# Constants on GpSimd, a fourth room for tiles, w and v first on VectorE, and the last part in pairs of tiles

### What is the reference?

```python
xn = layernorm(x)                                   # x: (8, 2048, 2048), one batch for each core
q, k, v = xn @ Wq.T + bq, xn @ Wk.T + bk, xn @ Wv.T + bv
kv = cumsum((elu(k) + 1) * v, axis=tokens)
s = ((elu(q) + 1) * kv * SCALE) @ Wo.T + bo
z = fwht(xn * SU_ug) / 64                           # Walsh-Hadamard transform of 2048
u, g = z @ W_up.T * (Ws_up * 64), z @ W_gate.T * (Ws_gate * 64)    # 8192 columns each
h = fwht(silu(g) * u * SU_dp) / 64                  # transform of 8192
out = x + s * silu(h @ W_down.T * (Ws_dp * 64))
```

### What was edited?

The constants derived from the inputs move from VectorE (at tile 4 of the opening) to GpSimd (at its start). The late tiles of x take turns in four rooms, the fourth in the second weight buffer; the raw weights of job 0 are loaded after tile 10 in place of tile 5, and their sums and casts come later. VectorE makes the last sums of the first half ahead of two other groups, and in each quad does `v` right after `w`, ahead of the low part of z, the epilogue of tile 11 and a build; a scan goes from the epilogue to places in the next quad. ScalarE casts the first half of every odd job a quad later. In the last part, x, s and out lie in DRAM as blocks of a quad, and loads and stores move two tiles each; the last store is by single tiles.

```diff
-        xt += [(f16[:, 0:2048], f16[:, 2048:4096], stg[:, 0:2048])[i % 3] for i in range(9)]
+        xt += [(f16[:, 0:2048], f16[:, 2048:4096], stg[:, 0:2048], wring[1][:, 0:4096].bitcast(F32))[i % 4]
+               for i in range(9)]
...
 # sync: load_x, and the order of the opening
-                if i >= 10:
-                    wait_xn(e, i - 3)
+                if i >= 11:
+                    wait_xn(e, i - 4)
...
-                if i == 5:
+                if i == 10:
                     load_raw(0, 0)
                     load_raw(0, 1)
-                if i == 13:
+                if i == 12:
                     store_xr(0)
...
 # sync: the last part
-                for t, (p, o) in enumerate(FINAL):
+                for g in range(2):
                     if part(n - 2) == 3:
-                        e.wait_ge(s_po[n % 2][t].h, 16 * (fin(n - 2) // 2 + 1))
-                    e.dma_start(prev[n % 2][:, o:o + 512], acc_d[n % 16][:, o:o + 512]).then_inc(s_pt[n % 2][t].h, 16)
+                        e.wait_ge(s_po[n % 2][g].h, 16 * (fin(n - 2) // 2 + 1))
+                    c = slice(g * 1024, g * 1024 + 1024)
+                    e.dma_start(prev[n % 2][:, c], acc_d[n % 16][:, c]).then_inc(s_pt[n % 2][g].h, 16)
...
+            def load_fin(n, g):
+                c = slice(g * 1024, g * 1024 + 1024)
                 if fin(n) >= 1:
-                    e.wait_ge(s_fo.h, 4 * (fin(n) - 1) + t + 1)
+                    e.wait_ge(s_fo.h, 4 * (fin(n) - 1) + 2 * g + 2)
...
-                e.dma_start(xl[:, o:o + 512], place(xT_d, n, p)).then_inc(s_fl[t].h, 16)
-                e.dma_start(sl[:, o:o + 512], place(s_d, n, p)).then_inc(s_fl[t].h, 16)
+                e.dma_start(xl[:, c], xq_d[fin(n)][:, c]).then_inc(s_fl[g].h, 16)
+                e.dma_start(sl[:, c], s_d[fin(n)][:, c]).then_inc(s_fl[g].h, 16)
...
+            def store_out(n, g):
+                c = slice(g * 1024, g * 1024 + 1024)
+                e.wait_ge(s_fo.h, 4 * fin(n) + 2 * g + 2)
+                e.dma_start(out_d[fin(n)][:, c], prev[n % 2][:, c]).then_inc(s_po[n % 2][g].h, 16)
...
 # gpsimd: constants() at its start; opening
-                if i == 6:
+                if i == 10:
                     wsum(0, 0)
-                if i == 8:
+                if i == 13:
                     wsum(0, 1)
...
+            wait_xn(e, 14)
+            wsum(1, 0)
             sums0(6)
+            wsum(1, 1)
             sums0(7)
-            wsum(1, 0)
-            wsum(1, 1)
...
 # scalar
-                if i == 10:
+                if i == 12:
                     wcast(0, 0)
+                if i == 14:
                     wcast(0, 1)
...
                 if n % 4 == 0 and n >= 4:
+                    wcast(nxt - 1, 0)
                     wcast(nxt - 1, 1)
...
-                if n % 4 == 3:
-                    wcast(nxt + 1, 0)
...
 # vector: opening
-                if i == 4:
-                    constants()
                 if i % 2 == 0 and i >= 4:
                     sums0(i // 2 - 2)
+            for i in range(4):
+                sums0_last(0, i)
             sums0(6)
             sums0(7)
-            for i in range(4):
-                sums0_last(0, i)
...
 # vector: quad
                 s_w.inc(e.tensor_tensor(mw[n % 2], bank(n, 1)[:], mw[n % 2], op=ALU.add))
-                z_low(n, 1)
-                if n >= 1:
-                    epilogue(n - 1, 11)
-                build(n, 1)
                 e.wait_ge(s_mm.h, 7 * n + 3)
...
                 s_v.inc(e.tensor_tensor(vr[n % 2], bank(n, 2)[:], mw[n % 2], op=ALU.add))
+                z_low(n, 1)
+                if n >= 1:
+                    epilogue(n - 1, 11)
+                build(n, 1)
...
                 final(n - 1, 1)
+                scan(n - 1, 0)
                 build(n, 3)
...
+                scan(n - 1, 1)
                 epilogue(n, 21)
```

More of the change, by code:

```diff
@@ L124, in build_program @@
     x_d = nc.dram_tensor("x", [T, D], F32, kind="ExternalInput").ap()
-    xT_d = nc.dram_tensor("xT", [D, T], F32, kind="ExternalInput").ap()
+    xq_d = nc.dram_tensor("xq", [16, 128, 2048], F32, kind="ExternalInput").ap()
     wj_d = nc.dram_tensor("wj", [J_D, 2, 128, 2048], F32, kind="ExternalInput").ap()
@@ L129, in build_program @@
     mats_d = nc.dram_tensor("mats", [128, 512], BF16, kind="ExternalInput").ap()
-    out_d = nc.dram_tensor("out", [D, T], F32, kind="ExternalOutput").ap()
+    out_d = nc.dram_tensor("out", [16, 128, 2048], F32, kind="ExternalOutput").ap()
     xr_d = nc.dram_tensor("xr", [2, 2, 128, 4096], BF16, kind="Internal").ap()
@@ L136, in build_program @@
     ctx_d = nc.dram_tensor("ctx", [2, 2, 2, 128, 4096], BF16, kind="Internal").ap()
-    s_d = nc.dram_tensor("s", [D, T], BF16, kind="Internal").ap()
+    s_d = nc.dram_tensor("s", [16, 128, 2048], BF16, kind="Internal").ap()
     y_d = nc.dram_tensor("y", [2, 2, 128, 64 * 512], BF16, kind="Internal").ap()
@@ L200, in build_program @@
         ps_s = [gctx.enter_context(nc.psum_tensor(f"ps_s{i}", [128, 512], F32)) for i in range(2)]
-        s_con = sem("con"); s_der = sem("der_"); s_ldx = [sem(f"ldx{i}") for i in range(16)]
+        s_con = sem("con"); s_pc = sem("pc"); s_der = sem("der_"); s_ldx = [sem(f"ldx{i}") for i in range(16)]
         s_stat = sem("stat"); s_aggr = sem("aggr_"); s_vpe = sem("vpe"); s_sd = sem("sd"); s_rs = sem("rs")
@@ L222, in build_program @@
         s_wdc = sem("wdc"); s_wb = [sem("wb0"), sem("wb1")]; s_s2m = sem("s2m"); s_s2e = sem("s2e")
-        s_pl = [sem("pl0"), sem("pl1")]; s_pst = [sem("pst0"), sem("pst1")]; s_pt = [[sem(f"pt{i}{t}") for t in range(4)] for i in range(2)]; s_po = [[sem(f"po{i}{t}") for t in range(4)] for i in range(2)]; s_pa = sem("pa")
-        s_fl = [sem(f"fl{t}") for t in range(4)]; s_g = sem("g"); s_gm = sem("gm"); s_fo = sem("fo")
+        s_pl = [sem("pl0"), sem("pl1")]; s_pst = [sem("pst0"), sem("pst1")]; s_pt = [[sem(f"pt{i}{t}") for t in range(2)] for i in range(2)]; s_po = [[sem(f"po{i}{t}") for t in range(2)] for i in range(2)]; s_pa = sem("pa")
+        s_fl = [sem(f"fl{t}") for t in range(2)]; s_g = sem("g"); s_gm = sem("gm"); s_fo = sem("fo")
         PACC = {n: i for i, n in enumerate(m for m in range(2 * J_D, NQ) if part(m) > 0)}
@@ L240, in build_program @@
         PLACE = {12: 0, 21: 1, 11: 2, 22: 3}
+        at = lambda p: slice(512 * PLACE[p], 512 * PLACE[p] + 512)
         def done(p, n):
@@ L292, in wait_sums @@
             e.wait_ge(s_wc.h, 4 * j + 2 * u + 2)
-        FINAL = ((12, 512), (21, 1024), (11, 0), (22, 1536))
+        FINAL = (12, 21, 11, 22)
         fin = lambda n: n - 2 * (J_D + 24)
@@ L301, in wait_prev @@
             else:
-                e.wait_ge(s_pt[n % 2][PLACE[p]].h, 16 * (fin(n) // 2 + 1))
+                e.wait_ge(s_pt[n % 2][PLACE[p] // 2].h, 16 * (fin(n) // 2 + 1))
         blk = gctx.enter_context(nc.Block("main"))
@@ L373, in store_s @@
             def store_s(n):
-                h = half_of(n)
-                p = job(n) - J_WO
                 i = n - 2 * J_WO
                 e.wait_ge(s_se.h, 4 * i + 4)
-                dst = s_d.rearrange("(g e p) t -> g p e t", e=2, p=128)[p][:, :, h * 1024:(h + 1) * 1024]
-                e.dma_start(dst, sst[i % 2][:].rearrange("p (e t) -> p e t", e=2)).then_inc(s_ss[i % 2].h, 16)
+                e.dma_start(s_d[i], sst[i % 2][:]).then_inc(s_ss[i % 2].h, 16)
             def store_acc(n):
@@ L397, in load_acc, with store_last @@
                     return
-                for t, (p, o) in enumerate(FINAL):
+                for g in range(2):
                     if part(n - 2) == 3:
-                        e.wait_ge(s_po[n % 2][t].h, 16 * (fin(n - 2) // 2 + 1))
-                    e.dma_start(prev[n % 2][:, o:o + 512], acc_d[n % 16][:, o:o + 512]).then_inc(s_pt[n % 2][t].h, 16)
[L403 to L410, removed]
+                        e.wait_ge(s_po[n % 2][g].h, 16 * (fin(n - 2) // 2 + 1))
[3 more added lines that the diff above has]
+                c = slice(g * 1024, g * 1024 + 1024)
                 if fin(n) >= 1:
-                    e.wait_ge(s_fo.h, 4 * (fin(n) - 1) + t + 1)
-                elif t == 0:
+                    e.wait_ge(s_fo.h, 4 * (fin(n) - 1) + 2 * g + 2)
+                elif g == 0:
                     for i in range(2):
                         e.wait_ge(s_ss[i].h, 16 * 8)
-                e.dma_start(xl[:, o:o + 512], place(xT_d, n, p)).then_inc(s_fl[t].h, 16)
-                e.dma_start(sl[:, o:o + 512], place(s_d, n, p)).then_inc(s_fl[t].h, 16)
-            def store_out(n, t):
-                p, o = FINAL[t]
+                e.dma_start(xl[:, c], xq_d[fin(n)][:, c]).then_inc(s_fl[g].h, 16)
[4 more added lines that the diff above has]
+                e.dma_start(out_d[fin(n)][:, c], prev[n % 2][:, c]).then_inc(s_po[n % 2][g].h, 16)
+            def store_last(n, t):
+                c = slice(t * 512, t * 512 + 512)
                 e.wait_ge(s_fo.h, 4 * fin(n) + t + 1)
```

(80 more changed lines are left out.)

### What did one profiled run look like?

How to read it: one execution, slowest core, us unless ns; L and a number is a source line. 1 busy time by engine, 2 the same in 40 slices (tenths; PEclk the granted TensorE clock), 3 DMA queues, 4 the chain that set the end, 5 groups by cost and what they waited for, 6 DMA issues and landing times.

```text
span 3599.9 us, 53549 instructions; the slowest of 8 cores (3554.3 to 3599.9 us)
## 1 busy us (share of the span) xinstructions
PE 3358.3 (93%) x15296; PEld 1506.4 (42%) x15296; DVE 1985.5 (55%) x2639; ACT 1281.3 (36%) x2143; POOL 1975.3 (55%) x1529
## 2 busy tenths in 40 slices
PE   2899899998999999999999999998999999899776
PEld 2344343443444444444444444443444444343332
DVE  6677676777444444444444444445363553745766
ACT  5343545343333333333333333332344322222332
POOL 4646454646554555545555455555564666766453
PEclk9889999999999999999999999999999999999888
DMA  7245665454444444444444444455353656657788
GB/s 245 92 128 161 177 175 180 149 172 155 123 123 123 141 123 123 123 123 141 124 123 118 129 141 123 123 158 181 124 193 123 218 210 223 240 207 263 212 236 226
DMA packets 196728, 582.58 MB, mean 162 GB/s; under 512 B 20576, under 2 KB 115040, under 8 KB 151904
## 3 DMA queue, kind: packets, MB, share of 16 engines
q1 hardware_dynamic: 172096, 524.36, 44.0%
q0 software_dynamic: 2048, 33.56, 6.1%
q10 hardware_dynamic: 22304, 21.26, 2.6%
HBM read 465.85 MB, written 180.36 MB: 180 GB/s over the span
## 4 chain that ended last, share of the span: by engine, by line
PE 75%; DMA 9%; DVE 7%; issue 5%; ACT 2%; SPq 2%; POOL 1%; DVEq 0%; ACTq 0%; POOLq 0%
PE ps L659 72%; DMA out<-f 3%; PE ps_s L608 1%; DVE bset L911 1%; DMA raw<-wj 1%; PE ps_s L613 1%; DMA wbf<-wdb 1%; DMA f<-acc 1%; DVE stats L1008 1%; ACT re L690 1%; DVE re L933 1%; DMA sl<-s 1%; DVE stg L1073 1%; DMA z<-zhl 1%; SPq L417 0%
## 5 line engine op out<-in xcount | busy, mean ns | idle before, releaser
L659 PE MATMUL ps<-bset,wring 128*128 128x512 bf16 x14336 | 3267.5, 384 | 95.2 <-DVE bset L911 27.6
L515 POOL TENSOR_TENSOR wring<-raw 128x512 bf16<-128x512 f32 x1280 | 1741.1, 1388 | 1284.1 <-PE ps L659 1062.9
L659 PEld LDWEIGHTS ps<-bset,wring 128*128 128x128 bf16 x14336 | 1412.2, 99 | 1847.1 <-issue 266.1
L1060 DVE TENSOR_TENSOR stg<-ps,stg 128x512 f32<-128x512 f32 x256 | 176.7, 690 | 615.8 <-PE ps L659 585.5
L848 ACT COPY stg<-ps 128x512 f32<-128x512 f32 x256 | 149.4, 584 | 834.2 <-PE ps L659 834.0
L803 ACT CAST wring<-raw 128x512 bf16<-128x512 f32 x512 | 289.2, 619 | 315.1 <-DMA raw<-wj 281.3
L1073 DVE TENSOR_TENSOR stg<-ps,stg 128x512 f32<-128x512 f32 x256 | 176.1, 688 | 185.6 <-PE ps L659 181.1
L1089 DVE TENSOR_TENSOR stg<-stg,ps 128x512 f32<-128x512 f32 x256 | 175.0, 684 | 184.4 <-PE ps L659 184.3
L530 POOL TENSOR_TENSOR f<-f,stg 128x512 f32<-128x512 f32 x96 | 128.4, 1346 | 228.9 <-DVE stg L1098 163.2
L791 ACT COPY raw<-ps_s 128x512 f32<-128x512 f32 x256 | 149.3, 587 | 272.8 <-PE ps_s L613 250.9
L1105 DVE TENSOR_TENSOR stg<-ps,stg 128x512 f32<-128x512 f32 x240 | 165.1, 688 | 139.6 <-PE ps L659 139.5
(11 more groups left out here) (70 smaller groups left out, 1370.6 us busy)
## 6 DMA issues: line engine op xcount, KB each, us to landing
raw<-wj SPq DMA_DIRECT2D x192, 1024.0 KB, 6.5
acc<-f SPq DMA_DIRECT2D x48, 1024.0 KB, 4.4
wdb<-wd POOLq DMA_DIRECT2D x64, 512.0 KB, 6.6
y<-yst SPq DMA_DIRECT2D x256, 128.0 KB, 2.6
wbf<-wdb SPq DMA_DIRECT2D x64, 512.0 KB, 5.9
bset<-y SPq DMA_DIRECT2D x32, 1024.0 KB, 10.6
f<-acc SPq DMA_DIRECT2D x32, 1024.0 KB, 5.1
z<-zhl SPq DMA_DIRECT2D x64, 256.0 KB, 4.3
```

Source lines behind the costliest of these rows:

```text
L515: s_ws.inc(e.tensor_tensor(wring[j % 2][:, w * 1024 + u * 512:w * 1024 + (u + 1) * 512], raw[u][:, a * 512:(a + 1) * 512], raw[u][:, b * 5 ...
L659: ins = e.matmul(bank(n, role)[:], wring[j % 2][:, w * 1024 + k * 128:w * 1024 + (k + 1) * 128], b5d[:, b, h, k, :], start=(first and k == ...
L1060: s_w.inc(e.tensor_tensor(mw[n % 2], bank(n, 1)[:], mw[n % 2], op=ALU.add))
```

### How fast was the old version?

| what | value |
|---|---|
| time, median of 3 runs | 3587.09 us (3584.57 to 3587.82) |
| profiled execution | 3601.81 us, span of the slowest core 3599.9 us |
| TensorE busy | 3358.3 us, 93% of the span |
| VectorE, ScalarE, GpSimd busy | 1985.5, 1281.3, 1975.3 us |
| 0 to 120 us | TensorE matmuls 43 us, DMA share 0.76, then 0.57 |
| 800 to 2550 us | TensorE busy 1728.0 of 1750 us, granted clock 0.99 |
| 3400 to 3600 us | TensorE busy 148.2 of 200 us, granted clock 0.87, DMA share 0.87 |
| last 220 us, pieces of the last part | median from issue to landing: store of out 8.7 us, load of acc 6.4 us, load of wbf 7.2 us |

### What happened to the run time?

Change in run time: -1.1%.

The changed kernel takes 3554.91 us in the median against 3587.45 us. The ratio is 0.9887, with a 95% interval of 0.986 to 0.9913, which is 40.5 us of 3587.45. (The ratio leaves out one disturbed execution of 3945.6 us that stands in the median.) In the profiled execution the span of the slowest core is 3556.2 us.

A forecast was written before the change was run, and what follows sets the result against it. The prediction had TensorE set the time in the middle and wait at both ends, on VectorE and loads of x, then on transfers. Terms 14 + 20 + 22 = 56 us took 3587 to 3531 us, range 3497 to 3566.

The forecast's parts named there:

- the first two terms: The forecast gains of 14 us for the opening and 20 us for the quads in the middle.
- the third: The forecast gain of 22 us in the last part, from pieces of twice the length and half the issues.
- The opening, forecast 14 us: Until 114 us: constants off VectorE, a fourth room and earlier last sums win 14 of 25 us; the loads limit this.
- The quads, forecast 20 us: Middle of the kernel: TensorE idles 26.1 us for v and 17.6 for m3; 20 us of 43.7 are gained.
- part returns as other waits: Middle of the kernel: later work is pushed back, so only 20 us of 43.7 are counted as gain.
- The last part, forecast 22 us: Last part: transfers 87% busy, TensorE waits 29.9 us for wbf; twice the length and half the issues give back 22 us.
- The other side: Last part: pairs lengthen the out-store-to-acc-load loop, 4 us in 16 quads, 64 us, about 3595 us; slower has chance 0.05.

### Why was the prediction near, and where its sum failed?

**The main cause.** The kernel got 40.5 us faster (ratio 0.9887) by the order of work inside the quads and by the opening. With the quads' three moves alone (v right after w, the scan in the next quad, the cast a quad later) the kernel was 27 us faster (ratio 0.9925, 0.9886 to 0.9964); with the opening's change alone 18.7 us (0.9948, 0.993 to 0.9966); with the last part's change alone it was not faster (1.001, 0.9999 to 1.0021). These add up to 42 us, as well as such intervals can tell. The forecast was 14, 20 and 22 us for the opening, the quads and the last part. That its sum of 56 us came near is in part luck: the first two terms were 11.7 us too low and hid nearly half of what the third lacked.

**The opening, forecast 14 us: the mechanism right, the size low.** It was to win by taking 5.6 us of constants off VectorE, by starting late loads of x a tile earlier, and by moving the last sums out of TensorE's way. Alone it gave 18.7 us: quad 0 starts 10.5 us earlier, and the break in TensorE's work inside quad 0 (6.6 us before) is gone. The load on which the chain waits was no quicker (14.38 us against 11.49), but the late loads begin sooner: that of tile 14, of 0 to 15, at 58.64 us instead of 74.48. The raw weights of the first job, which the forecast didn't count, also went behind these loads; what each of the moves gave was not taken apart.

**The quads, forecast 20 us: right in kind, low in size.** TensorE waited 26.1 us for v, since VectorE did three other things between w and v, and 17.6 us for m3, ScalarE's copy of a step's bank, since ScalarE stood in front of a cast whose weights had not landed. In the changed kernel the first wait is gone and the second is 6.6 us. Both causes are real and separate. With v alone put back behind the other work, quads 4 to 48 took 640.1 us instead of 622.5, with the waits for v back at 25.7 us on one core; with the cast alone put back they took 633.2, with the waits for m3 at 14.6 us instead of 6.2. The forecast missed that a wait costs more than its idle time: with v put back one core took 25.5 us longer for quads 4 to 48, of which TensorE was idle for 14.4, and in the other 11.1 the same matmuls ran at a lower granted clock (0.97 against 0.99). It also said that part returns as other waits, and it did: with v put back quads 48 to 240 took 8.6 us less. There TensorE waits for bset, the sums of activation blocks, whose builds stand behind v in the changed kernel: over the kernel 27.6 us before, 36.5 after, and 31.0 with v put back, on core 1. What is left of either move in the whole, some 10 us, is no larger than the intervals (0.9894, 0.9875 to 0.9912, and 0.9893, 0.9868 to 0.9917, against 0.9887), so the stages show these causes and the whole times don't. About 9 us of the gain of quads 4 to 48 were not assigned.

**The last part, forecast 22 us: this is the step that failed, and it is why 40.5 us were measured and not 56.** The prediction took busy transfers (87%) and a wait of 29.9 us for wbf, the weights loaded behind them, as signs that longer pieces and fewer issues would give time back. Alone, the change gave none, and with everything changed the wait for wbf was still 25.1 us. A store or a load of twice the size takes about as long from issue to landing as one of the half (out 9.5 against 8.7 us, acc 6.4 and 6.4), but the same bytes take nearly the same engine time: 281 GB/s of busy time against 264. The Trainium skill, on its page "DMA: Bandwidth & Descriptors" under Specifications, gives 512 B as the smallest transfer that reaches line rate. By that rule pieces of 2 KB had nothing left to win from 4 KB; the trace nearly agrees, with 264 and 281 GB/s, 6% more. The issues that were saved became waiting: SyncE's queue waited 122.2 of 282 us for landed stores and finished tiles before, and 190.7 of 282 us after.

Fewer bytes give back a part. With most loads of x left out the transfers' busy share fell from 83% to 63%, quads 240 to 252 went from 213.2 to 202.7 us, and the end from 76.6 to 66.6. Those twelve quads would take some 163 us at 13.5 us a quad (an estimate from 650.2 us for the 48 quads before them), so most of the loss stayed. In the changed kernel TensorE was idle for 36.8 of 213 us there, mostly waiting for wbf, and its granted clock was 0.91, against 1.00 from 800 to 2550 us, with pieces at the lower level of 1.2 GHz (0.52 from 3352 to 3359 us, around a wait of 8.1 us for wbf): the loss is waits and a lower clock. By the rows of SyncE's queue the waits come from a ring: SyncE waits for a pair of tiles to be finished, stores out, waits for it to land, and only then loads the next acc into the same room, with the loads of wbf behind it. Pairs of tiles keep the ring as it was. That a ring of another shape (a room more, or loads on another queue) would give the time back is argued, not shown: it wasn't tried.

**The other side.** The strongest way to a slower kernel was that the pairs make this ring longer, by 4 us a quad. It did not: quads 240 to 252 were 3 us shorter with the pairs alone, and the end 5.5 us longer.

**What the sum left out.** The granted clock. In the profiled execution of the changed kernel two cores, one of them the slowest, ran 161 us at 0.81, and their quads 4 to 48 took 643 and 648 us where the other six took 618 to 626. Without it the slowest core of that execution would probably have been another, at 3537.1 us. In the kernel before, six cores had such a stretch from 121 us on. Their quads 0 to 4 took 63 to 68 us against 57 on the two without, and their quads 4 to 48 took 654 to 665 us against 651 and 662. It cost less there because TensorE had waits to lose: from 122 to 284 us a core with the stretch got through 613 matmuls and one without through 657, while in the changed kernel it was 615 and 721 over the 161 us of its stretch. Whether the change moves such a stretch is not shown: the kernels with one part alone show it before quad 60 on two cores or none, in one profiled execution each.

### What carries over to other kernels?

In a fixed program order, look for the instruction whose result the bounding engine waits for and for what stands ahead of it on its own engine: an item that isn't needed yet, or one that may itself wait for a transfer, is paid by everybody behind it. Price it by stage, because the work pushed back returns as waits where another result is short. A transfer queue that was busy 87% was not the whole limit here: follow what its issuing engine waits for before making the pieces longer, and take bytes away in one run to see how far they count.

### What did the runs show of the hardware?

A lowered granted clock of 0.81 came in one stretch of the same length, 161 to 162 us, in three traces (the changed kernel, the kernel before, and the one with the last part's change alone), under steady matmuls, and on some cores of a die alone. The changed kernel, cores 0 and 3, 385 to 546 us (TensorE busy, weight loads, VectorE, ScalarE, GpSimd, granted clock, DMA share, GB/s):

```profile
385.00:546.00 161.00, 161.00 (x615) 66.73 (x614) 112.26 (x141) 73.53 (x125) 76.67 (x66) 0.81 0.58 165
...
385.00:546.00 161.00, 156.38 (x721) 69.84 (x720) 129.95 (x163) 83.68 (x146) 99.11 (x81) 1.00 0.66 190
```

On core 0 the clock was 0.81 of full speed, between the levels of 1.2 and 2.4 GHz; TensorE was busy throughout and got through 615 matmuls, while core 3 at 1.00 did 721 with some waits. The engine had been running quads on both cores for 290 us. Core 0 in the next 161 us:

```profile
546.00:707.00 161.00, 157.59 (x730) 70.98 (x729) 125.43 (x154) 77.21 (x134) 90.77 (x66) 1.00 0.59 168
```

In the kernel before a stretch of the same length began at 121 to 122 us on six cores, on one of them with a short break; here core 1:

```profile
122.00:284.00 162.00, 161.13 (x613) 66.23 (x611) 116.94 (x142) 56.53 (x96) 84.78 (x71) 0.81 0.33 107
```

The Trainium skill, on its page "TensorE: Matmul & The Clock Gate", Part 1, tells of a limit on peak current that takes a whole die to 13/16 of the clock once three of its cores run dense matmuls, and holds it while the load lasts. The level agrees (0.81), the rest does not in these traces: two cores of the die had it while core 3 beside them had 1.00, and it ended after some 161 us with the same load going on. Shorter pieces at 0.81 came in the last part of three traces: with the opening's change alone on two cores, with the last part's alone on the four of one die, and with v put back on two.
